# One-core audio tower: spread transfers merged into one, variance on PSUM strips with its root by logarithm and exponential, three orders changed

## The chip, the cores and the metric

The kernel runs on one core of one Trainium2 chip. The metric is the device time of one execution in microseconds (us); lower is better. Engines are named as the profile names them: PE (TensorE matmul), PEld (its weight loads), DVE (VectorE), ACT (ScalarE), POOL (GpSimd) and SP (SyncE, which here only issues DMAs).

## The reference

An input x of 32 batches of 256 tokens with 64 features goes through three layers. All is float32.

```python
# token selection: 204 of 256 tokens of each batch, by score, in falling order
scores = einsum('bnd,d->bn', x, w) + b
top_scores, top_indices = top_k(scores, 204)
h = take_along_axis(x, top_indices[..., None], 1) * sigmoid(top_scores)[..., None]

# attention over the 204 tokens of one batch, one head of 64
z = layernorm(h)
q, k, v = z @ Wq.T + bq, z @ Wk.T + bk, z @ Wv.T + bv
h = h + softmax(q @ k.T / 8) @ v @ Wo.T + bo

# mixture of experts: 8 experts 64 -> 128 -> 64, the best two of each token
xn = layernorm(layernorm(h)) * gamma + beta
top_vals, top_idx = top_k(xn @ Wr + br, 2)
w_full = softmax(top_vals) put at top_idx
h = h + sum over e of w_full[e] * (gelu(xn @ W1[e] + b1[e]) @ W2[e] + b2[e])
```

The layernorm divides by the root of the variance plus 1e-5. Attention masks a row where the first element of q or k is zero.

## The kernel before

**Tiling.** The 32 batches are cut into 8 units of 4 (`UNITS = 8`, `UB = 4`). A unit's activations lie transposed: features on partitions, tokens on the free axis. Two batches share the 128 partitions (64 features each, the two `halves`, index p), and two such pairs with two half-rows of 102 tokens each (G = 4 groups g of Q = 102) stand side by side, so a unit is a tile of 128 x 408. All eight units are in flight in a software pipeline written out by hand: there is one loop over stages s on every engine, in which `unit(s, lag)` says which unit a step works on. An order is thus the order of the lines in each engine's program (PE 970 to 1064, DVE 1283 to 1382, ACT 654 to 745, POOL 474 to 508, SP 362 to 405); engines wait for each other with semaphores.

**One unit's way through the attention stages.** PE makes scores and gathers the chosen rows into H; ACT copies H and squares it (`sq`). The first layernorm's reciprocal root goes like this:

- `variance` (PE, L812) multiplies `sq` by `ones2`, two columns of ones on one half each, in eight passes, so that the variance lies with tokens on 102 partitions and 8 columns.
- `var_eps` (DVE, L1140) adds epsilon, `inverse_std` (POOL, L443) raises to the power -0.5, `turn_std` (PE, L819) transposes to 8 x 102, `copy_stdT` (ACT, L551) copies it out.
- `write_std` (SP, L308) writes the 8 x 102 numbers to HBM, `read_std` (SP, L312) reads them back through `spread` (L303): one DMA for each half of the partitions, which repeats a row of 408 numbers over 64 partitions, into `rbc`.
- `normalise` (DVE, L1146) multiplies the centred H by `rbc` and gives `zT`. PE waits for it with the projections (`project`), `values` and the next unit's centring.

For unit 0 alone, `spread_std0` (PE, L823) spreads the reciprocals by matmul instead of by HBM.

The softmax denominators take a like way: `one_over_den` (DVE: `rden`, `rden_q`, `rden_qk`), transpose, `copy_denT` (ACT, `rdenT`), `write_den`, `read_den` (both on SP, the read through `spread`, into `rdbc`), then POOL's `attn`, and DVE's `residual` (H). The second layernorm (`rstd2`, `rbc2`, giving `uT`) too. SP's queue holds all these in one order, and each issue waits there for its own data.

**Softmax.** `scores` (PE) gives two S tiles of a pair of batches, `row_max` (DVE, `nmax`) their maxima, `softmax` (ACT, `E`) the exponentials with their sums. In `softmax(u, h, [r])` h is the pair and r one of its parts.

**Experts.** `route` (DVE, L1227, in four parts) finds the two best experts, with the softmax of two as a Tanh of half their gap (`gap_tanh`, ACT, L620). The weights `mix` are transposed, written to HBM (`mixd`) and read back by `read_mix` (L269), half a unit's experts at a time: again one DMA for each half of the partitions, 4 x 408 numbers spread over 64 partitions, into one of three buffers `mb`. SP issues the first reads, ACT the later ones between its own activations. The expert stage then runs over 64 units of work (8 units x 8 experts): PE L943 and gelu on ACT (L635) make `hid`, PE L957 multiplies by the second weights, DVE's `weighted` (`ye`, L1273) multiplies by `mb`, POOL adds up (`acc`).

Of the kernel before, what the change touches and what calls it, by code (L numbers as in the profile page):

```python
# [6 lines left out]
def audio_tower_kernel(  # L7
# [35 lines left out]
    B, N, D = x.shape  # L43
# [25 lines left out]
    with ctx:  # L69
# [10 lines left out]
        ones2 = sb("ones2", [P, 2])  # L80
        tie = sb("tie", [P, 3, P])
# [49 lines left out]
        veps = sb("veps", [Q, 2 * G])  # L131
        rstd = sb("rstd", [Q, 2 * G])
        rstdT = sb("rstdT", [2 * G, Q])
# [31 lines left out]
        tanh = sb("tanh", [Q, 2 * G])  # L165
        lean = sb("lean", [Q, 2 * G, NE])
# [17 lines left out]
        c_ps, var_ps, rstdT_ps = PD[3][:, 0, 0:C], PD[3][0:Q, 0, C:C + 2 * G], PD[3][0:2 * G, 0, C:C + Q]  # L184
# [38 lines left out]
        rstdTp_ok, rstdT_ok, rstdd_ok, rb_in, z_ok = sem("rstdTp_ok"), sem("rstdT_ok"), sem("rstdd_ok"), sem("rb_in"), sem("z_ok")  # L223
# [13 lines left out]
        mb_in = [[sem(f"mb_in{i}_{h}") for h in range(2)] for i in range(MB)]  # L237
        TOP = 17
# [9 lines left out]
        K = UNITS * NE  # L248

# [19 lines left out]
        def read_mix(queue, n, half):  # L269
            queue.wait_ge(mixd_ok, 16 * (n + 1))  # L270
            if n >= MB:
                queue.wait_ge(ye_ok, NE * (n - MB + 1))
            e0, e1 = half * NE // 2, (half + 1) * NE // 2
            for i, p in enumerate(halves):
                queue.dma_start(mb[n % MB][p, e0:e1, :].rearrange("p e c -> p (e c)"),
                                mixd[n, i * NE + e0:i * NE + e1, :].rearrange("e c -> (e c)").partition_broadcast(D))\
                    .then_inc(mb_in[n % MB][half], 16)

        @block.sync
        def _(sp):  # L280
# [22 lines left out]
            def spread(dst, line, done):  # L303
                for i, p in enumerate(halves):
                    sp.dma_start(dst[p, :], line[i * G:(i + 1) * G, :].rearrange("g q -> (g q)").partition_broadcast(D))\  # L305
                        .then_inc(done, 16)

            def write_std(u):  # L308
                sp.wait_ge(rstdT_ok, u)
                sp.dma_start(rstdd[u], rstdT[:, :]).then_inc(rstdd_ok, 16)  # L310

            def read_std(u):  # L312
                sp.wait_ge(rstdd_ok, 16 * u)
# [101 lines left out]
        def _(pool):  # L415
# [39 lines left out]
            def scale_out(u):  # L455
                pool.wait_ge(OT_ok, u + 1)
                pool.wait_ge(rd_in, 32 * (u + 1))
# [53 lines left out]
        def _(act):  # L511
# [39 lines left out]
            def copy_stdT(u):  # L551
                act.wait_ge(rstdTp_ok, u + 1)
                if u >= 2:
                    act.wait_ge(rstdd_ok, 16 * (u - 1))
                act.activation(rstdT[:, :], rstdT_ps, ACT.Copy).then_inc(rstdT_ok, 1)
# [64 lines left out]
            def gap_tanh(n):  # L620
                act.wait_ge(top, TOP * n + 13)
                act.activation(tanh[:, :], gap[:, :], ACT.Tanh, scale=0.5).then_inc(tanh_ok, 1)
# [30 lines left out]

            exp_neg(0)
# [6 lines left out]
            for s in range(UNITS):  # L661
# [5 lines left out]
                if s == 1:  # L667
                    act.wait_ge(rstdTp_ok, 1)
# [8 lines left out]
                if (u := unit(s, 1)) is not None:  # L677
                    copy_q(u)
                    copy_k(u)
                    softmax(u, 0, [0])  # L680
                if s >= 1:
                    copy_stdT(s)
                if (u := unit(s, 1)) is not None:
                    softmax(u, 0, [1])
                if (u := unit(s, 2)) is not None:
                    copy_denT(u)
                if (u := unit(s, 3)) is not None:
                    squares2(u)
                if s == UNITS - 1:
                    gap_tanh(0)  # L690
                if (u := unit(s, 2)) is not None:
                    copy_OT(u)
# [4 lines left out]
                if (u := unit(s, 1)) is not None:  # L697
                    softmax(u, 1)
# [49 lines left out]
        def _(pe):  # L748
# [70 lines left out]
            def turn_std(u):  # L819
# [599 lines left out]
```

## Time and profile before

| | |
|---|---|
| median of 2 runs | 263.69 us (262.73 to 264.64) |
| the profiled execution | 265.68 us |
| its span in the profile | 263.5 us |
| PE busy | 232.4 us (88%), 1585 matmuls |
| PEld busy | 130.8 us (50%) |
| DVE busy | 167.6 us (64%) |
| ACT busy | 140.2 us (53%) |
| POOL busy | 119.0 us (45%) |
| DMA | 19795 packets, 27.20 MB, mean 103 GB/s |

The durations used later come from that one profiled execution. Busy shares are means over stages that differ: up to about 139 us the attention pipeline runs, with the first expert work from 126 us on, then the expert stage. The second part of the page cuts the span into 40 slices of 6.6 us; its digits are tenths.

### The profile page before, as it was taken

The page shows a single profiled execution, that of the slowest core. Times are in us where ns is not written, and L with a number is a line of the kernel's source. Part 1 is how long each engine was busy: PE and PEld are TensorE (multiplying, and loading weights), DVE is VectorE, ACT ScalarE, POOL GpSimd, SP SyncE. Part 2 cuts the span into 40 slices and gives each one's busy share as a digit, 9 for nine tenths or more (in the row PEclk, how much of TensorE's full clock was granted, in tenths as well). Part 3 has the DMA queues.
Part 4 walks back from the last instruction along what each step waited for, and adds up shares of the span by engine and source line. Part 5 has one row for each costly group of instructions (what it writes and reads, how often), then busy time and mean ns, then how long its engine had stood idle before and what let it go on. Part 6 is the DMA issues. An engine that isn't in the chain of part 4 may idle for free.

```text
span 263.5 us, 5026 instructions
## 1 busy us (share of the span) xinstructions
PE 232.4 (88%) x1585; PEld 130.8 (50%) x1585; DVE 167.6 (64%) x512; ACT 140.2 (53%) x341; POOL 119.0 (45%) x112
## 2 busy tenths in 40 slices
PE   0679976988979798998889999999999999999992
PEld 0427754666656566675654344434434444443430
DVE  5697595577878878757574348465566628374353
ACT  1311383364837566666467554556464675456650
POOL 2515340433523234333304477648665546646662
PEclk9999997569999999999799999999999999999998
DMA  4256341133222132120256392290748466293911
GB/s 114 38 144 178 83 132 37 60 69 115 68 81 97 37 116 65 34 65 33 63 135 162 69 204 52 74 215 7 182 108 201 118 153 175 50 236 81 212 34 32
DMA packets 19795, 27.20 MB, mean 103 GB/s; under 512 B 5306, under 2 KB 16826, under 8 KB 19770
## 3 DMA queue, kind: packets, MB, share of 16 engines
q10 hardware_dynamic: 6256, 13.50, 21.7%
q1 hardware_dynamic: 13514, 13.38, 18.8%
q8 instruction: 13, 0.21, 0.4%
q14 instruction: 12, 0.10, 0.1%
HBM read 24.89 MB, written 1.98 MB: 102 GB/s over the span
## 4 chain that ended last, share of the span: by engine, by line
PE 60%; DVE 12%; issue 10%; DMA 6%; POOL 4%; SPq 3%; ACT 2%; ACTq 0%; POOLq 0%; DVEq 0%
PE PD L943 17%; PE PD L957 16%; DMA rdbc<-rdend 3%; PE PD L869 3%; PE PD L893 3%; DVE ahead L1127 3%; PE PD L858 3%; SPq L305 2%; PE PD L810 2%; DMA X<-in_x 2%; PE PD L847 2%; DVE nmax L1171 2%; POOL rstd L447 2%; PE PD L903 2%; PE PD L815 2%
## 5 line engine op out<-in xcount | busy, mean ns | idle before, releaser
L1280 DVE SCALAR_TENSOR_TENSOR ye<-PD,b_col,mb 128x408 f32<-128x408 f32 x64 | 40.9, 640 | 47.4 <-PE PD L957 46.2
L635 ACT ACTIVATE hid<-PD,b_eff 128x816 f32<-128x816 f32 x64 | 56.7, 936 | 26.5 <-PE PD L943 25.5
L471 POOL TENSOR_TENSOR acc<-acc,ye 128x408 f32<-128x408 f32 x52 | 54.7, 1052 | 32.6 <-DVE ye L1280 30.1
L943 PE MATMUL PD<-uT,w_g 64*128 64x408 f32 x256 | 53.0, 530 | 0.4 <-ACT hid L635 0.4
L957 PE MATMUL PD<-hid,w_sb 128*64 128x408 f32 x256 | 51.1, 519 | 0.2 <-DVE ye L1280 0.2
L596 ACT ACTIVATE E<-PD,nmax 102x204 f32<-102x204 f32 x64 | 26.6, 422 | 25.0 <-DVE nmax L1171 25.0
L957 PEld LDWEIGHTS PD<-hid,w_sb 128*64 128x64 f32 x256 | 15.5, 136 | 32.0 <-issue 26.6
L943 PEld LDWEIGHTS PD<-uT,w_g 64*128 64x128 f32 x256 | 21.9, 186 | 19.2 <-ACT hid L635 6.1
L447 POOL TENSOR_TENSOR rstd<-veps,neg_half 102x8 f32<-102x8 f32 x8 | 13.1, 1638 | 39.0 <-DVE veps L1144 39.0
L453 POOL TENSOR_TENSOR rstd<-veps,neg_half 102x8 f32<-102x8 f32 x8 | 13.1, 1638 | 31.1 <-DVE veps L1198 19.7
L1171 DVE TENSOR_REDUCE nmax<-PD 102x2 f32<-102x408 f32 x32 | 17.1, 577 | 13.5 <-PE PD L869 13.5
L1127 DVE SCALAR_TENSOR_TENSOR ahead<-srow,score,PD 128x256 bf16<-128x256 f32 x56 | 23.3, 473 | 1.4 <-DMA srow<-scored 1.4
L798 PE MATMUL PD<-pick,X 128*64 128x204 f32 x128 | 16.4, 407 | 1.9 <-DVE pick L1136 1.9
L881 PE MATMUL PD<-ident,E 102*102 102x102 f32 x128 | 14.9, 262 | 2.4 <-ACT ET L606 1.3
L869 PE MATMUL PD<-kT,qT 64*102 64x204 f32 x128 | 16.7, 383 | 0.0
L893 PE MATMUL PD<-ET,v 102*64 102x204 f32 x128 | 15.8, 374 | 0.0
L810 PE MATMUL PD<-H,center 128*128 128x408 f32 x16 | 8.1, 594 | 8.3 <-DVE zT L1154 7.5
L1136 DVE TENSOR_TENSOR pick<-row_no,PD 128x1632 f32<-128x1632 f32 (+1 forms) x10 | 15.1, 1508 | 0.1
L441 POOL TENSOR_TENSOR X<-X,gate 128x512 f32<-128x512 f32 x8 | 8.3, 1042 | 14.7 <-DVE gate L1112 9.2
L881 PEld LDWEIGHTS PD<-ident,E 102*102 102x102 f32 x128 | 12.1, 136 | 5.6 <-ACT E L596 3.8
L606 ACT ACTIVATE ET<-PD 102x816 f32<-102x816 f32 x14 | 11.9, 852 | 3.3 <-PE PD L881 3.3
L471 POOL TENSOR_TENSOR acc<-H,ye 128x408 f32<-128x408 f32 x8 | 8.4, 1048 | 10.7 <-DVE ye L1280 10.7
(153 smaller groups left out, 338.6 us busy)
## 6 DMA issues: line engine op xcount, KB each, us to landing
mb<-mixd ACTq DMA_DIRECT2D x28, 408.0 KB, 5.7
srow<-scored SPq DMA_DIRECT2D x7, 512.0 KB, 3.8
rdbc<-rdend SPq DMA_DIRECT2D x16, 102.0 KB, 2.8
rbc<-rstd2d SPq DMA_DIRECT2D x16, 102.0 KB, 2.8
mb<-mixd SPq DMA_DIRECT2D x4, 408.0 KB, 5.1
X<-in_x ACTq DMA_DIRECT2D x6, 256.0 KB, 2.9
rbc<-rstdd SPq DMA_DIRECT2D x14, 102.0 KB, 2.8
out<-y SPq DMA_DIRECT2D x7, 204.0 KB
```

The costliest lines, as they stand in the source:

```text
L447: pool.tensor_tensor(rstd[:, :], veps[:, :], neg_half[:, :], ALU.pow).then_inc(rstd_ok, 1)
L471: pool.tensor_tensor(acc[n % 4][:, :], H[:, n, :] if e == 0 else acc[n % 4][:, :], ye[k % 4][:, :], ALU.add)\
L596: last = act.activation(E[pr][:, p, qt, :], S_ps[pr][:, p, qt * S:(qt + 1) * S], ACT.Exp, bias=nmax[pr][:, p * R + qt:p * R + qt + 1], sca ...
L635: act.activation(hid[k % 4][:, :, :], hid_ps[k % 2][:, :, 0:C], ACT.Gelu, bias=b1_eff[:, e:e + 1]).then_inc(hid_ok, 1)
L869: last = pe.matmul(S_ps[pr][:, p, qt * S:(qt + 1) * S], qT[halves[p ^ pr], pr, qt * Q:(qt + 1) * Q], kT[halves[p ^ pr], pr, :], start=True ...
L881: last = pe.transpose(ET_ps[:, p, kt * S + qt * Q:kt * S + (qt + 1) * Q], E[pr][:, p, qt, kt * Q:(kt + 1) * Q], ident[0:Q, 0:Q])
L893: last = pe.matmul(OT_ps[halves[p], cols(pr, 0, R)], v[u % 2][:, pr, kt, p, 0:D], ET[pr][:, p, kt * S:(kt + 1) * S], start=(kt == 0), stop ...
L943: last = pe.matmul(hid_ps[k % 2][:, p, 0:C], w1_g[halves[p], e, :], uT[halves[p], n, :], start=True, stop=True)
L957: last = pe.matmul(y_ps[k % 2][halves[p], :], w2_sb[:, e, :], hid[k % 4][:, p, :], start=True, stop=True)
L1127: dve.scalar_tensor_tensor(out=ahead[:, g, :], in0=line, scalar=score[u % 3][:, g:g + 1], in1=order[:, (1 - t) * P:(1 - t) * P + N], op0=A ...
L1171: dve.tensor_reduce(nmax[pr][:, p * R:(p + 1) * R], S_ps[pr][:, p, :].rearrange("q (r s) -> q r s", r=R), AX.X, ALU.max, negate=True).then ...
L1280: dve.scalar_tensor_tensor(out=ye[k % 4][:, :], in0=y_ps[k % 2], scalar=b2_col[:, e:e + 1], in1=mb[n % MB][:, e, :], op0=ALU.add, op1=ALU. ...
```

## The change

**Transfers.** `spread` and `read_mix` issue one DMA for all 128 partitions in place of one for each half. The source is now a three-dimensional pattern: two rows, each repeated 64 times, each 408 (or 1632) numbers long. All waits for them count 16 instead of 32.

**First variance.** `variance` is four matmuls with `ones32` (128 x 32, of which two columns hold ones) as weights and `sq` as the moving side; each writes a strip of 32 partitions of `var_ps`, 128 x 102, in which only partitions 32g and 32g + 1 carry numbers. ACT takes `log_v` (Ln), `veps` (Identity with epsilon as bias) and `root` (Exp of -0.5 times the logarithm) in `root_std`; POOL improves the root with one Newton step of four operations (`mend_a`, `mend_b`, `mend_a`, `rstd`). `var_eps`, `turn_std` and `copy_stdT` go. `write_std` reads the strips in two DMAs of four rows each. `spread_std0` has selecting columns of `ident` as weights. ACT's first table is loaded by a line of its own, and the first `gap_tanh` uses Exp, with three small DVE operations behind it that turn it into the same number.

**Orders.** On PE `variance` stands ahead of `values`, and `scores(u, 1)` ahead of `attend(u, 1)`. On DVE `normalise` stands ahead of `one_over_den`, and `row_max(s - 1, 1)` directly behind `normalise2`. On ACT `root_std` stands ahead of the softmax, and `copy_denT` behind most of it.

The core of the diff:

```diff
         def read_mix(queue, n, half):
...
-            for i, p in enumerate(halves):
-                queue.dma_start(mb[n % MB][p, e0:e1, :].rearrange("p e c -> p (e c)"),
-                                mixd[n, i * NE + e0:i * NE + e1, :].rearrange("e c -> (e c)").partition_broadcast(D))\
-                    .then_inc(mb_in[n % MB][half], 16)
+            rows = mixd[n].rearrange("(p e) c -> p e c", p=2)[:, e0:e1, :].rearrange("p e c -> p (e c)")
+            queue.dma_start(mb[n % MB][:, e0:e1, :].rearrange("p e c -> p (e c)"),
+                            rows[:, None, :].to_broadcast([2, D, NE // 2 * C])).then_inc(mb_in[n % MB][half], 16)
...
             def spread(dst, line, done):
-                for i, p in enumerate(halves):
-                    sp.dma_start(dst[p, :], line[i * G:(i + 1) * G, :].rearrange("g q -> (g q)").partition_broadcast(D))\
-                        .then_inc(done, 16)
+                rows = line.rearrange("(p g) q -> p (g q)", p=2)[:, None, :].to_broadcast([2, D, C])
+                sp.dma_start(dst[:, :], rows).then_inc(done, 16)
 
             def write_std(u):
-                sp.wait_ge(rstdT_ok, u)
-                sp.dma_start(rstdd[u], rstdT[:, :]).then_inc(rstdd_ok, 16)
+                sp.wait_ge(rstd_ok, u + 1)
+                for p in range(2):
+                    sp.dma_start(rstdd[u, p * G:(p + 1) * G, :], rstd[p:P:32, :]).then_inc(rstdd_ok, 16)
...
             def inverse_std(u):
                 pool.wait_ge(veps_ok, u + 1)
-                if u >= 1:
-                    pool.wait_ge(rstdTp_ok, u)
-                pool.tensor_tensor(rstd[:, :], veps[:, :], neg_half[:, :], ALU.pow).then_inc(rstd_ok, 1)
+                pool.wait_ge(root_ok, u + 1)
+                pool.tensor_tensor(mend_a[:, :], veps[:, :], root[:, :], ALU.mult).then_inc(mend_ok, 1)
+                pool.wait_ge(mend_ok, 3 * u + 1)
+                pool.tensor_tensor(mend_b[:, :], mend_a[:, :], root[:, :], ALU.mult).then_inc(mend_ok, 1)
+                pool.wait_ge(mend_ok, 3 * u + 2)
+                pool.tensor_scalar(mend_a[:, :], mend_b[:, :], -0.5, 1.5, ALU.mult, ALU.add).then_inc(mend_ok, 1)
+                pool.wait_ge(mend_ok, 3 * u + 3)
...
+                pool.tensor_tensor(rstd[:, :], mend_a[:, :], root[:, :], ALU.mult).then_inc(rstd_ok, 1)
...
+            def root_std(u):
+                act.wait_ge(varp_ok, u + 1)
+                if u >= 1:
+                    act.wait_ge(rstd_ok, u)
+                act.activation(log_v[:, :], var_ps, ACT.Ln, bias=eps_col[:, 0:1]).then_inc(log_ok, 1)
+                act.activation(veps[:, :], var_ps, ACT.Identity, bias=eps_col[:, 0:1]).then_inc(veps_ok, 1)
+                act.wait_ge(log_ok, u + 1)
+                act.activation(root[:, :], log_v[:, :], ACT.Exp, scale=-0.5).then_inc(root_ok, 1)
...
             def variance(u):
                 pe.wait_ge(sq_ok, u + 1)
                 for g in range(G):
-                    last = pe.matmul(var_ps.rearrange("q (p g) -> q p g", g=G)[:, :, g], sq[:, g * Q:(g + 1) * Q], ones2[:, :],
+                    last = pe.matmul(var_ps[32 * g:32 * (g + 1), :], ones32[:, :], sq[:, g * Q:(g + 1) * Q],
                                      start=True, stop=True)
                 last.then_inc(varp_ok, 1)
...
-                variance(s)
...
-                if s >= 1:
-                    turn_std(s)
+                if (u := unit(s, 1)) is not None:
+                    scores(u, 1)
```

What the engines' programs look like before and after is shown at the places that matter. First, SP's queue in one stage; the names are the destination and source tiles (`rstdd`, `rdend` and `rstd2d` are the lines in HBM; the destination `rbc` stands for both `rbc` and `rbc2`, `rdbc` is the denominators'). Before:

```order
L310 DMA rstdd<-rstdT 8x102
L319 DMA rdend<-rdenT 8x102
L305 DMA rbc<-rstdd 64x408 x2
L305 DMA rdbc<-rdend 64x408 x2
L329 DMA rstd2d<-rstd2T 8x102
L305 DMA rbc<-rstd2d 64x408 x2
```

and with the change:

```order
L320 DMA rstdd<-rstd 4x102 x2
L329 DMA rdend<-rdenT 8x102
L315 DMA rbc<-rstdd 128x1x408
L315 DMA rdbc<-rdend 128x1x408
L339 DMA rstd2d<-rstd2T 8x102
L315 DMA rbc<-rstd2d 128x1x408
```

The order is the same: the read of `rstdd` stands behind the write of `rdend`. Each pair of reads has become one, and the write of `rstdd` two.

ACT's program in the same stage (E and den are the softmax's exponentials and sums, sq the second layernorm's squares, OT the copy of the attention's output). Before:

```order
L586 ACTIVATE kT<-PD,bk_col 128x408
L596 ACTIVATE E,den<-PD,nmax 102x204 x2
L555 ACTIVATE rstdT<-PD 8x102
L596 ACTIVATE E,den<-PD,nmax 102x204 x2
L561 ACTIVATE rdenT<-PD 8x102
L618 ACTIVATE sq<-PD 128x408
L612 ACTIVATE OT<-PD 128x408
L543 ACTIVATE expneg<-score 128x8
L596 ACTIVATE E,den<-PD,nmax 102x204 x4
```

and with the change:

```order
L608 ACTIVATE kT<-PD,bk_col 128x408
L574 ACTIVATE log_v<-PD,eps_col 128x102
L575 ACTIVATE veps<-PD,eps_col 128x102
L577 ACTIVATE root<-log_v 128x102
L618 ACTIVATE E,den<-PD,nmax 102x204 x6
L640 ACTIVATE sq<-PD 128x408
L618 ACTIVATE E,den<-PD,nmax 102x204 x2
L583 ACTIVATE rdenT<-PD 8x102
L634 ACTIVATE OT<-PD 128x408
L562 ACTIVATE expneg<-score 128x8
```

The three functions of the root stand ahead of all E's, and the copy `rdenT`, which stood behind four E's, now stands behind eight and the square.

ACT's program in the expert stage, where it issues the mix transfers between the gelus (`hid`). Before:

```order
L635 ACTIVATE hid<-PD,b_eff 128x816 x2
L275 DMA mb<-mixd 64x1632 x2
L635 ACTIVATE hid<-PD,b_eff 128x816 x2
L275 DMA mb<-mixd 64x1632 x2
```

and with the change:

```order
L660 ACTIVATE hid<-PD,b_eff 128x816 x2
L286 DMA mb<-mixd 128x1x1632
L660 ACTIVATE hid<-PD,b_eff 128x816 x2
L286 DMA mb<-mixd 128x1x1632
```

Nothing has moved; of each half's two DMAs one is left, with 128 rows.

## Rows read from the trace of the kernel before

**Rows 1.** The page: clock in 40 slices of 6.6 us, chain's share by line.

```profile
PEclk9999997569999999999799999999999999999998
...
PE PD L943 17%; PE PD L957 16%; DMA rdbc<-rdend 3%; PE PD L869 3%; PE PD L893 3%; DVE ahead L1127 3%; PE PD L858 3%; SPq L305 2%; PE PD L810 2%; DMA X<-in_x 2%; PE PD L847 2%; DVE nmax L1171 2%; POOL rstd L447 2%; PE PD L903 2%; PE PD L815 2%
```

**Rows 2.** Windows: us, then busy (count) of PE, PEld, DVE, ACT, POOL; PEclk, DMA share, GB/s.

```profile
133.00:134.00 1.00, 1.00 (x14) 0.65 (x10) 0.73 (x2) 0.65 (x3) 0.00 (x0) 1.00 1.05 235
252.00:252.50 0.50, 0.50 (x4) 0.24 (x4) 0.46 (x2) 0.00 (x0) 0.09 (x1) 1.00 0.38 103
93.00:93.50 0.50, 0.50 (x8) 0.34 (x6) 0.50 (x2) 0.00 (x0) 0.50 (x1) 1.00 0.96 369
160.00:258.00 98.00, 97.23 (x544) 41.39 (x540) 55.08 (x162) 56.38 (x83) 60.95 (x58) 1.00 0.53 124
```

**Rows 3.** Waits of DVE: waiter, releaser, us in total, times, longest us.

```profile
DVE ye L1280 <- PE PD L957: 46.2, 26, 3.1
...
DVE ye L1280 <- DMA mb<-mixd: 0.4, 1, 0.4
```

**Rows 4.** Timeline of DVE, zT alone: start us, us, instruction.

```profile
41.05 0.57 DVE L1154 TENSOR_TENSOR zT<-PD,rbc 128x408 f32<-128x408 f32 x1
...
59.15 0.58 DVE L1154 TENSOR_TENSOR zT<-PD,rbc 128x408 f32<-128x408 f32 x1
...
101.02 0.58 DVE L1154 TENSOR_TENSOR zT<-PD,rbc 128x408 f32<-128x408 f32 x1
...
126.01 0.57 DVE L1154 TENSOR_TENSOR zT<-PD,rbc 128x408 f32<-128x408 f32 x1
```

**Rows 5.** Timeline of POOL and DVE around a blocked and a free rden_q.

```profile
86.53 1.04 POOL L460 TENSOR_TENSOR attn<-OT,rdbc 128x408 f32<-128x408 f32 x1
86.69 0.90 DVE L1181 SCALAR_TENSOR_TENSOR rden_q<-v,rden 102x8 f32<-102x8 f32 x1
...
112.92 0.17 DVE L1181 SCALAR_TENSOR_TENSOR rden_q<-v,rden 102x8 f32<-102x8 f32 x1
...
116.72 0.64 DVE L1191 SCALAR_TENSOR_TENSOR H<-H,bo_col,attn 128x408 f32<-128x408 f32 x1
```

**Rows 6.** The page: DMA issues, KB each, us from issue to landing.

```profile
mb<-mixd ACTq DMA_DIRECT2D x28, 408.0 KB, 5.7
...
rbc<-rstdd SPq DMA_DIRECT2D x14, 102.0 KB, 2.8
```

**Rows 7.** Timeline of ACT in the stage of 101 us.

```profile
106.85 0.43 ACT L596 ACTIVATE E<-PD,nmax 102x204 f32<-102x204 f32 x1 [2.16 <-DVE nmax L1171]
...
107.67 0.23 ACT L555 ACTIVATE rstdT<-PD 8x102 f32<-8x102 f32 x1
...
108.62 0.23 ACT L561 ACTIVATE rdenT<-PD 8x102 f32<-8x102 f32 x1
109.27 0.51 ACT L618 ACTIVATE sq<-PD 128x408 f32<-128x408 f32 x1 [0.42 <-PE PD L903]
```

**Rows 8.** Timeline of SP's queue in that stage, and its first mix read.

```profile
107.93 0.27 SPq L310 DMA_DIRECT2D rstdd<-rstdT  x1
108.88 0.27 SPq L319 DMA_DIRECT2D rdend<-rdenT  x1
109.25 1.09 SPq L305 DMA_DIRECT2D rbc<-rstdd  x2
...
130.50 0.60 SPq L275 DMA_DIRECT2D mb<-mixd  x1
```

**Rows 9.** Timeline of PE in that stage: the variance and the transpose.

```profile
104.44 0.80 PE L815 MATMUL PD<-ones,sq 128*102 128x2 f32 x8
...
107.25 0.25 PE L821 MATMUL PD<-ident,rstd 102*8 102x102 f32 x1 [0.31 <-POOL rstd L447]
```

**Rows 10.** The page: a group of POOL, busy us, mean ns, idle before it.

```profile
L447 POOL TENSOR_TENSOR rstd<-veps,neg_half 102x8 f32<-102x8 f32 x8 | 13.1, 1638 | 39.0 <-DVE veps L1144 39.0
```

**Rows 11.** The chain of waits, near its end: start us, us, instruction.

```profile
254.79 0.65 DVE ye L1280
```

More of the change, by code:

```diff
@@ L130, in audio_tower_kernel @@
         sq = sb("sq", [P, C])
-        veps = sb("veps", [Q, 2 * G])
-        rstd = sb("rstd", [Q, 2 * G])
-        rstdT = sb("rstdT", [2 * G, Q])
+        veps = sb("veps", [P, Q])
+        log_v = sb("log_v", [P, Q])
+        root = sb("root", [P, Q])
+        mend_a = sb("mend_a", [P, Q])
+        mend_b = sb("mend_b", [P, Q])
+        rstd = sb("rstd", [P, Q])
+        eps_col = sb("eps_col", [P, 1])
         rbc = sb("rbc", [P, C])
@@ L165, in audio_tower_kernel @@
         tanh = sb("tanh", [Q, 2 * G])
+        one_over = sb("one_over", [Q, 2 * G])
+        share = sb("share", [Q, 2 * G])
         lean = sb("lean", [Q, 2 * G, NE])
@@ L248, in audio_tower_kernel @@
         K = UNITS * NE
+        LN_EXP = 6
         def unit(s, lag):
@@ L621, in gap_tanh @@
                 act.wait_ge(top, TOP * n + 13)
-                act.activation(tanh[:, :], gap[:, :], ACT.Tanh, scale=0.5).then_inc(tanh_ok, 1)
+                if n == 0:
+                    act.activation(tanh[:, :], gap[:, :], ACT.Exp, scale=-1.0).then_inc(tanh_ok, 1)
+                else:
+                    act.activation(tanh[:, :], gap[:, :], ACT.Tanh, scale=0.5).then_inc(tanh_ok, 1)
             def copy_mT(n):
@@ L992, in _ @@
                     project(u)
+                variance(s)
+                if (u := unit(s, 1)) is not None:
                     values(u)
-                variance(s)
                 if (u := unit(s, 1)) is not None:
@@ L1001, in _ @@
                     attend(u, 0)
-                if s >= 1:
-                    turn_std(s)
+                if (u := unit(s, 1)) is not None:
+                    scores(u, 1)
                 if (u := unit(s, 2)) is not None:
@@ L1008, in _ @@
                     centre2(u)
-                if (u := unit(s, 1)) is not None:
-                    scores(u, 1)
                 if (u := unit(s, 3)) is not None:
@@ L1287, in _ @@
             dve.memset(block_mean[halves[1], halves[1]], 1.0 / D)
+            for i, p in enumerate(halves):
+                dve.memset(ones32[p, i:i + 1], 1.0)
             dve.memset(ones2[halves[0], 0:1], 1.0)
@@ L1305, in _ @@
                 one_hot(1, [pr])
-            var_eps(0)
             gate_value(2)
@@ L1315, in _ @@
                     compare(u, 0)
-                if (u := unit(s, 2)) is not None:
-                    one_over_den(u)
                 normalise(s - 1)
@@ L1320, in _ @@
                     compare(u, 1)
+                if (u := unit(s, 2)) is not None:
+                    one_over_den(u)
                 if s == UNITS - 1:
@@ L1325, in _ @@
                 copy_v(s - 1)
-                var_eps(s)
                 if s == UNITS - 1:
@@ L1331, in _ @@
                     normalise2(u)
+                row_max(s - 1, 1)
                 if s == UNITS - 1:
@@ L1339, in _ @@
                     dve.wait_ge(dve_prep, 8)
-                row_max(s - 1, 1)
                 if (u := unit(s, 3)) is not None:
```

74 lines of the change are left out of this document (39 added, 35 removed).

## The prediction, made before the changed kernel ran

> **What bounds the kernel now.** Start with the chain of waits [rows 1]. From about 139 us on it is little but PE's two expert lines, L943 and L957, which hold a third of the span: the expert stage is bound by PE (97.2 of 98 us busy [rows 2]). DVE waits there for PE (46.2 us over the kernel) and for a mix transfer only 0.4 us [rows 3]. Before that stands the attention pipeline, eight stages long, which zT paces. Its starts are at 27.34, 41.05, 59.15, 73.47, 87.74, 101.02, 113.22 and 126.01 us (some of them in [rows 4]): the stages from the third on take 18.1, 14.3, 14.3, 13.3, 12.2 and 12.8 us. The 18.1 ran with half the granted clock (the 5 and 6 of the PEclk line in [rows 1]; a slice is 6.6 us). zT stands in DVE's order behind rden_q, which took 0.90 us instead of the 0.17 of a later stage while POOL's attn ran [rows 5].
>
> Then look at what moves the data. Each of the 16 mix transfers of the expert stage is now two DMAs of 408 KB, and each line of reciprocals (rstd, rden, rstd2) two of 102 KB [rows 6]. While only mix halves move, the 16 DMA engines are busy (share 1.05 at 235 GB/s). While only a store of y moves, the share stays at 0.38 [rows 2]. That is 6 of 16, and 6 is the largest number up to 16 that divides the store's outermost count, 102 rows; 64 rows divide by 16. I read this as: a transfer is dealt out along its outermost count, to as many engines as divide it. This reading carries the forecast.
>
> **The change, part by part.**
>
> *The merged transfers.* One DMA of 128 rows replaces two of 64 (the SP and ACT orders of the section on the change). Its source is no longer one row repeated 64 times, but two rows, each repeated 64 times: outermost count 2. By the reading above it goes to 2 engines instead of 16. The price of a byte on one engine: the best row is 369 GB/s at a share of 0.96, so 369 / (16 x 0.96) = 24.0 GB/s; the worst is the mix rows' 235 / (16 x 1.05) = 14.0 GB/s [rows 2]. With 14 engines out of the way nothing rivals the two, so I take 24 GB/s. A mix half is 2 x 408 KB = 0.836 MB: 0.836 / 48 = 17.4 us, where it now takes 0.836 / 235 = 3.6. At 14 GB/s it is 29.9 us. A line of reciprocals is 0.209 MB: 4.35 us of transfer. Its landing was 2.8 us after the issue, some 0.3 of that transfer, so 2.5 + 4.35 = 6.9 us.
>
> The Trainium skill, page "DMA: Bandwidth & Descriptors", section "Why a DMA increments its semaphore by 16 and not by 1", says the same in words: the number of engines divides the slowest dimension of source and destination both. By that rule, the trace agrees for 102 rows (share 0.38), and no row here shows a source of outermost count 2. The same page's "Rules for kernel authors" speaks for the other outcome: use one transfer of 128 partitions in place of two halves. That is rival B below.
>
> *Mix transfers in the expert stage.* One unit of eight experts takes PE about 14 us (98 us over seven units [rows 2]); two halves on two engines take 34.8. Three buffers and an issue up to a unit ahead keep a second half queued, so the two engines run without pause and become the bound: 16 x 17.4 = 279 us. PE would idle more than half the time; with half the clock a unit is some 27 us of PE, still under 34.8, so the clock changes nothing there.
>
> *The loop of zT.* In the stage that starts at 101.02, rstdT was copied at +6.65 and rdenT at +7.60, and SP issued write_std at +6.91, write_den at +7.86, read_std at +8.23 [rows 7, 8]. SP's order is unchanged: read_std stands behind write_den. But ACT now copies rdenT behind four more E's and a square: 4 x 0.41 + 0.51 later, less the 0.14 of rstdT and 0.35 by which the shorter variance lets scores start sooner. The copy comes at +9.3, write_den at +9.55, read_std at +9.9. It carries read_den, the srow and POOL's attn with it; the early rstd gains nothing from its shorter path, as it waits at SP until then. On two engines: zT 6.9 after the issue, +16.8; and read_den's transfer is queued behind read_std's, 4.35 later, so attn ends at zT + 5.5. residual, ahead of copy_v and row_max on DVE, waits for it: it began 3.5 after zT (116.72 in [rows 5] for a zT at 113.22), now 5.5, so 2.0 more. The stage is 18.8 us.
>
> *zT ahead of one_over_den.* Takes 1.1 to 1.3 us from the path where POOL's attn blocked rden_q [rows 5]. Under the new loop DVE is ready (+12.5) before the transfer lands, so it is worth nothing by itself.
>
> *The first variance.* PE: four products onto 32-row strips instead of eight passes with an output of two columns. Those took 0.80 [rows 9]; between nothing (four at once) and 0.8, I take 0.4. turn_std's 0.25 and the 0.31 waited before it go. ACT: Ln, Identity and Exp of 102 columns replace one copy of 0.23; nearest rows are 0.23 (102 columns) and 0.51 (408), so 0.75, inside the 2.16 us that ACT idles before the first E [rows 7]. If that idle were gone it would cost 0.75 a stage. POOL: four products of 102 columns for a power of 1.64 [rows 10]; attn's 1.05 for 408 columns [rows 5] puts them between 1.05 and 4.2 in all, I take 1.8. Even 4.2 lies under SP's wait for rdenT. DVE: one small op less a stage, three more in route(0). Two writes of four rows (0.27 each) replace one of eight. Exp instead of Tanh and the table load moved ahead cost nothing that a row shows.
>
> *Sum against the profiled execution (265.68 us).* zT of unit 1 at 41.2; second stage 13.4 + 6.9 = 20.3 (half clock, as before); four stages of 18.8; the last 19.9 (routing lengthens it): zT of unit 7 at 156.6. The first mix read was issued 4.5 us after it (130.50 [rows 8]), so 161; 3 more for a fallen clock in some stages, 164. Then 279 of mix, 20 for five lines of reciprocals that share the two engines, 5 for stores that use them too. From the last half's arrival to the end 11 (254.79 to 265.68 [rows 11]). Together 164 + 279 + 20 + 5 + 11 = 479. That execution was 2.0 us above the median of the runs shown (263.69), so 477; rounded, **480 us**.
>
> **The rivals.**
>
> *A (the forecast): two engines.* For it: share 0.38 of a store. Against it: no row shows outer counts that differ between source and destination; the engines could be chosen by the destination's 128 alone. Its own range: with 26 GB/s an engine and shorter stages 410 to 450, with 18 GB/s 164 + 371 + 43 = 578 and clock losses on top, so 410 to 610. Chance 0.80.
>
> *A', two engines, each as slow as in the mix rows:* 16 x 29.9 = 478, in all about 690. For it: the 14 GB/s is of this very kind of packet. Against: there 16 engines read together, and the same engines did 24 elsewhere. Chance 0.06.
>
> *B, sixteen engines (the other side).* The merged DMA moves as fast as two did, and saves an issue (0.5 us). Then a stage is 9.9 + 2.8 + 0.1 = 12.8, under the old mean of 14.0 in stages three to five [rows 4]: -3.6. First zT -0.7 (spread_std0's 16 passes shorter, var_eps gone); second stage, half clock, 16.4 for 18.1: -1.7; sixth 12.8 for 12.2, +0.6; the last +0.6, as route(0, 3) is longer. Sum -4.8: 258.9 from the median. It decides from the point where a merged line lands in under about 4 us. If the fallen clock of 43 to 56 us also goes, another 4 less: 255. Chance 0.14, half of it within 2%.
>
> **How the numbers follow.** A 0.80, A' 0.06, B 0.14. Predicted is A, 480 us. The range 410 to 610 holds nearly all of A and leaves B and A' out: just under 0.8 of the whole. About 2% (5.3 us) is what a measurement of this kernel tells from no change. Slower: A and A', 0.86. B splits into 0.07 faster (a lower clock loss) and 0.07 within 2%.
>
> **What the profile would show.** If A is right: the mix DMAs, 16 of 816 KB, land 18 to 35 us after the issue; the DMA share in the expert stage is near 0.125 at 45 to 50 GB/s; DVE's ye waits for mb for over 150 us in all; PE is busy less than half of the stage and the granted clock there is often 0.5; zT waits for rbc<-rstdd and its starts are 18 to 21 us apart. The variance step is right if ACT's three functions fit before the first E, and rdenT's copy comes last after eight E's. Shares near 1 and landings near 5 us for the mix would make A wrong at once; then zT's starts should be about 13 apart, held by read_std behind write_den, and if they are nearer 12, my step on SP's queue is wrong.

## The result, and the profile after

The changed kernel takes **502.42 us** (median of 11 runs, 499.57 to 504.52); the kernel before took 264.34 us beside it. The ratio is 1.912, with an interval of 1.902 to 1.922 (here and below ratios leave disturbed runs out and medians don't, so the two can differ by some tenths of a per cent up to one). The profiled execution took 502.94 us, with a span of 501.2 us.

The page of the changed kernel: busy times, clock, share of the DMA engines, the chain's shares and the DMA issues.

```profile
PE 290.7 (58%) x1578; PEld 150.3 (30%) x1578; DVE 165.8 (33%) x511; ACT 145.3 (29%) x358; POOL 117.9 (24%) x136
...
PEclk9987978767766775776589769776977777775775
DMA  3531211111101011111111111111121111111110
...
DMA 71%; PE 15%; DVE 5%; issue 4%; ACT 3%; POOL 1%; SPq 1%; ACTq 0%; DVEq 0%; POOLq 0%
DMA mb<-mixd 26%; DMA mixd<-mT 13%; DMA rstd2d<-rstd2T 11%; DMA rbc<-rstd2d 11%; DMA rdend<-rdenT 4%; PE PD L979 4%; DMA rbc<-rstdd 3%; PE PD L824 2%; ACT E L618 1%; PE PD L930 1%; DVE ye L1304 1%; PE PD L903 1%; PE PD L836 1%; PE PD L869 1%; DVE ahead L1150 1%
...
mb<-mixd ACTq DMA_DIRECT2D x14, 816.0 KB
```

The work of the engines is nearly what it was (DVE 165.8 us, before 167.6); the chain that was PE's two expert lines [rows 1] is now DMA for 71% of the span. The DMA line shows mostly ones, that is one or two of sixteen engines, where the mean share of the expert stage was 0.53 [rows 2]. In the chain stand not only the big reads of the mix, but also small writes, mixd (25.5 KB) and rstd2d (3.2 KB).

Windows of the changed kernel, columns as in [rows 2]; the first holds nothing but a mix transfer:

```profile
222.00:224.00 2.00, 2.00 (x14) 0.68 (x10) 0.04 (x1) 0.00 (x0) 0.00 (x0) 1.00 0.12 52
185.00:498.00 313.00, 161.62 (x693) 66.82 (x689) 69.28 (x200) 74.57 (x122) 73.02 (x69) 0.73 0.14 52
```

A share of 0.12 is two engines of sixteen, at 52 GB/s, 26 GB/s each. Over the whole expert stage it stays at 0.14.

DVE's waits, columns as in [rows 3], which had 0.4 us for the mix:

```profile
DVE ye L1304 <- DMA mb<-mixd: 157.9, 13, 15.4
DVE H L1208 <- POOL attn L479: 53.5, 8, 19.4
DVE zT L1171 <- DMA rbc<-rstdd: 34.5, 7, 7.0
DVE uT L1219 <- DMA rbc<-rstd2d: 27.4, 6, 14.1
```

zT starts at 27.60, 44.80, 63.88, 84.03, 107.24, 130.40, 153.90 and 176.87 us; some of the rows, as in [rows 4]:

```profile
84.03 0.58 DVE L1171 TENSOR_TENSOR zT<-PD,rbc 128x408 f32<-128x408 f32 x1 [5.21 <-DMA rbc<-rstdd]
...
107.24 0.58 DVE L1171 TENSOR_TENSOR zT<-PD,rbc 128x408 f32<-128x408 f32 x1 [4.53 <-DMA rbc<-rstdd]
```

Up to 84 us they are 17 to 20 apart, from there on 23. The chain of waits (start us, us, what) shows what holds a stage of 23, and then what holds a unit of the expert stage:

```profile
127.33 0.25 ACT rstd2T L589
127.60 7.12 DMA rstd2d<-rstd2T
134.73 7.31 DMA rbc<-rstd2d
142.07 0.59 DVE uT L1219
...
142.80 1.71 PE PD L925 x2
144.53 0.52 ACT sq L640
145.10 1.54 PE PD L930 x8
146.64 1.44 PE PD L903 x8
148.08 2.92 PE PD L824 x16
151.00 0.28 PE PD L860
151.30 0.26 ACT rstd2T L589
...
370.42 12.10 DMA mixd<-mT
382.54 19.64 DMA mb<-mixd
402.26 0.65 DVE ye L1304
403.05 3.08 PE PD L979 x8
406.13 0.80 PE PD L948 x4
406.95 0.51 ACT mT L653
407.47 12.60 DMA mixd<-mT
```

From one rstd2T to the next are 23.97 us: the write of 3.2 KB takes 7.12, the merged line read back 7.31, and the rest, from uT by way of the next unit's centring, squares, variance and transpose, 9.5. Some of that rest is PE's order: the transpose of rstd2 stands behind other work of PE (1.44 us of transposes of E, 2.92 us of gathering rows) and starts at 151.00, 2.4 us after POOL had rstd2 ready (148.62). The write of 3.2 KB does not take 7 us by itself: in the run with all halves (below) it was issued at 84.37 us and its read at 86.60, 2.2 later. Here it lands when the merged lines issued ahead of it have moved and the engines fall idle, from which I conclude that it stands behind them on the engines that they share. Windows of that stage:

```profile
130.00:134.00 4.00, 2.87 (x18) 1.30 (x18) 2.64 (x12) 0.51 (x1) 0.00 (x0) 0.60 0.14 52
134.00:136.00 2.00, 2.00 (x28) 1.40 (x22) 0.25 (x1) 1.55 (x5) 1.05 (x1) 0.95 0.01 4
142.00:146.00 4.00, 2.60 (x8) 1.41 (x8) 3.49 (x5) 2.40 (x11) 0.00 (x0) 0.50 0.00 0
```

From 142 to 146 us nothing moves at all. So the stage isn't bound by what two engines can carry, but by the loop: each step waits for the one before it, and two of the steps are made long by the two engines.

The same goes on in the expert stage: a mixd write of 25.5 KB takes 12.1 us, as it lands only when the second mix half ahead of it has, and the next unit's reads are issued only then. A unit takes 37.1 us (370.42 to 407.47) where two halves at 52 GB/s need 32.2. Of these 4.9 us the engines are idle for some 2 (their share is 0.00 from 420 to 421 us, for instance); in the rest they carry other transfers, such as the stores of y.

### The profile page after: what moved, and what is told of

Its sections match the earlier page's. It is cut to its first block, busy times and chain, and to the rows that moved or that the text cites. A ratio compares the mean times of both kernels' runs of the same rounds, so it can differ in the third digit from the quotient of the medians.

```text
span 501.2 us, 5022 instructions
## 1 busy us (share of the span) xinstructions
PE 290.7 (58%) x1578; PEld 150.3 (30%) x1578; DVE 165.8 (33%) x511; ACT 145.3 (29%) x358; POOL 117.9 (24%) x136
## 4 chain that ended last, share of the span: by engine, by line
DMA 71%; PE 15%; DVE 5%; issue 4%; ACT 3%; POOL 1%; SPq 1%; ACTq 0%; DVEq 0%; POOLq 0%
DMA mb<-mixd 26%; DMA mixd<-mT 13%; DMA rstd2d<-rstd2T 11%; DMA rbc<-rstd2d 11%; DMA rdend<-rdenT 4%; PE PD L979 4%; DMA rbc<-rstdd 3%; PE PD L824 2%; ACT E L618 1%; PE PD L930 1%; DVE ye L1304 1%; PE PD L903 1%; PE PD L836 1%; PE PD L869 1%; DVE ahead L1150 1%
## 5 line engine op out<-in xcount | busy, mean ns | idle before, releaser
L979 PE MATMUL PD<-hid,w_sb 128*64 128x408 f32 x256 | 70.7, 681 | 115.6 <-DVE ye L1304 105.1
L1304 DVE SCALAR_TENSOR_TENSOR ye<-PD,b_col,mb 128x408 f32<-128x408 f32 x64 | 40.2, 639 | 182.9 <-DMA mb<-mixd 157.9
L979 PEld LDWEIGHTS PD<-hid,w_sb 128*64 128x64 f32 x256 | 19.3, 168 | 156.8 <-issue 139.6
L965 PE MATMUL PD<-uT,w_g 64*128 64x408 f32 x256 | 63.8, 623 | 0.0
L965 PEld LDWEIGHTS PD<-uT,w_g 64*128 64x128 f32 x256 | 26.7, 229 | 27.2 <-issue 14.5
L925 PE MATMUL PD<-H,center 128*128 128x408 f32 x16 | 10.8, 772 | 41.1 <-DVE uT L1219 41.1
L479 POOL TENSOR_TENSOR attn<-OT,rdbc 128x408 f32<-128x408 f32 x8 | 8.4, 1047 | 96.6 <-issue 86.1
L836 PE MATMUL PD<-H,center 128*128 128x408 f32 x16 | 13.5, 946 | 24.5 <-DVE zT L1171 23.7
L472 POOL TENSOR_TENSOR rstd<-veps,neg_half 102x8 f32<-102x8 f32 x8 | 13.1, 1642 | 46.5 <-DVE veps L1215 46.5
L824 PE MATMUL PD<-pick,X 128*64 128x204 f32 x128 | 21.2, 497 | 4.8 <-DVE pick L1159 3.4
L1208 DVE SCALAR_TENSOR_TENSOR H<-H,bo_col,attn 128x408 f32<-128x408 f32 x8 | 5.9, 740 | 53.5 <-POOL attn L479 53.5
L1171 DVE TENSOR_TENSOR zT<-PD,rbc 128x408 f32<-128x408 f32 x8 | 4.7, 582 | 34.5 <-DMA rbc<-rstdd 34.5
```

What stands on the lines that cost most here:

```text
L824: last = pe.matmul(hT_ps[halves[p], cols(pr, 0, R)], X[:, u * UB + b, t * D:(t + 1) * D], pick[u % 2][:, b * T + t, :], start=(t == 0), st ...
L836: pe.matmul(c_ps, center[:, :], H[:, u, :], start=True, stop=True).then_inc(cp_ok, 1)
L925: pe.matmul(c2_ps, center[:, :], H[:, u, :], start=True, stop=True).then_inc(c2p_ok, 1)
L965: last = pe.matmul(hid_ps[k % 2][:, p, 0:C], w1_g[halves[p], e, :], uT[halves[p], n, :], start=True, stop=True)
L979: last = pe.matmul(y_ps[k % 2][halves[p], :], w2_sb[:, e, :], hid[k % 4][:, p, :], start=True, stop=True)
L1304: dve.scalar_tensor_tensor(out=ye[k % 4][:, :], in0=y_ps[k % 2], scalar=b2_col[:, e:e + 1], in1=mb[n % MB][:, e, :], op0=ALU.add, op1=ALU. ...
```

## The experiments

All are compared with runs of the kernel before on the same chip (medians 263.3 to 265.3 us).

**All transfers in halves.** Undoes the merging, keeps the rest of the change.

```diff
-                rows = line.rearrange("(p g) q -> p (g q)", p=2)[:, None, :].to_broadcast([2, D, C])
-                sp.dma_start(dst[:, :], rows).then_inc(done, 16)
+                for i, p in enumerate(halves):
+                    sp.dma_start(dst[p, :], line[i * G:(i + 1) * G, :].rearrange("g q -> (g q)").partition_broadcast(D))\
+                        .then_inc(done, 16)
```

(the same in `read_mix`, and the waits at 32)

> The changed kernel with both kinds of transfer put back to one DMA for each half of the partitions (waits at 32); variance, root and orders stay changed. Theory (the whole loss is the merged transfers, which run on two DMA engines): 259 us, 255 to 264, DMA landings of the mix near 5.7 us, zT starts about 13 us apart. Rival (the new variance and the new orders cost on their own, hidden behind the transfers in the changed kernel): over 268 us.

Measured: 265.15 us (12 runs, 261.6 to 271.8), before 263.92. The loss of 238 us is gone, so it is the merging. The rest of the change brings nothing that these runs can tell, and not the 5 us forecast for it in the prediction's case of sixteen engines: the medians are 1.2 us apart (no interval is on record here; the run with one row repeated, below, keeps the rest of the change too and has one). zT of the last unit starts at 126.28 us, before at 126.01, although from 41 to 60 us this profile had a granted clock of 0.92 and the one of before 0.64.

**The kernel before with the transfers merged,** and nothing else.

> The kernel before with the two kinds of transfer merged and nothing else. Theory: it is as slow as the changed kernel, 480 to 510 us (mix transfers 16 x 17 to 20 us behind a pipeline whose zT starts are 18 to 23 us apart). Rival (part of the loss is in the variance or the orders): below 470 us.

Measured: 492.95 us (2 runs), ratio 1.868 (1.854 to 1.882). Merging alone costs 229 of the 238 us. The other 9 are the pipeline's, so with merged lines the rest of the change costs time: here the last zT starts at 166.91 us, in the changed kernel at 176.87.

**Only the mix in halves, and only the lines in halves.** Each takes one half of the edit above.

> The changed kernel with the mix transfers alone in halves; the lines of reciprocals stay merged. Theory: zT of the last unit stays near 177 us as in the changed kernel, and the expert stage is PE's again, about 139 us from there (265.7 less 126.0 of the kernel before): 316 us, up to 330 if the merged lines of the last units hold up PE. If the lines' merging cost little and the mix were all of the loss: under 290 us.

> The changed kernel with the lines of reciprocals alone in halves; the mix transfers stay merged. Theory: zT of the last unit near 123 us, first mix read near 128, then 16 transfers of 17 to 19 us and 11 to the end: 411 to 445 us. The two single effects together (this one less 259, and the mix halves' run less 259) should give about the whole loss of 243 us; a sum well above it would mean that the two share their wait.

Measured: 345.02 us with merged lines alone (344.52 and 345.52), 430.39 us with merged mix alone (426.97 and 433.82). Over the run with all halves that is 79.9 and 165.2 us, together 245 for a loss of 237, so the two share little of their wait. The first was 15 us above its expectation. Its last zT starts at 176.31 us, as expected, but from there to the end of the span (342.7) are 166 us, where the kernel before has 137: the clock is lower at first (0.75 from 176 to 210 us, 0.95 from 126 to 160 before), and the merged lines of the last units hold up the first experts too (from 176 us on uT waits 12.5 us for its line and H 20.2 us behind attn; from 126 us on in the kernel before 0.8 and 3.4).

**The outermost count.** The mix as one DMA of 128 rows with outermost counts 4 and 8 in place of 2.

```diff
-            rows = mixd[n].rearrange("(p e) c -> p e c", p=2)[:, e0:e1, :].rearrange("p e c -> p (e c)")
...
-                            rows[:, None, :].to_broadcast([2, D, NE // 2 * C])).then_inc(mb_in[n % MB][half], 16)
+            rows = mixd[n].rearrange("(p e) c -> p (e c)", p=4)
...
+                            rows[:, None, :].to_broadcast([4, P // 4, NE // 2 * C])).then_inc(mb_in[n % MB][half], 16)
```

(for 8, rows of two units in the same way, each repeated 16 times; the first unit keeps 4)

> The lines of reciprocals in halves; the mix transfers stay one DMA of 128 rows, but the source has an outermost count of 4 (four groups of four rows of mixd, each repeated 32 times) in place of 2. Same bytes, same packets; which expert's row lands on which partition is changed. Theory (the outermost count of the source sets the number of engines): four engines, half the time of a transfer, 8.3 to 9 us in place of 16.6 to 17.9; 16 of them are 139 us, about what PE needs, so with start (135), stores and writes in between and end the kernel takes 285 to 305 us. Rival (a merged DMA with a repeated row in the middle is slow by itself, whatever the outermost count): 430 us as with count 2.

> As the run with count 4, with an outermost count of 8 (rows of two units, each group repeated 16 times; the first unit 4). Theory: eight engines, 4.2 to 4.5 us a transfer, PE bounds the expert stage again: 265 to 275 us. Rival: 430 us.

And both kinds of transfer with one row repeated 128 times:

```diff
-                sp.dma_start(dst[:, :], rows).then_inc(done, 16)
+                sp.dma_start(dst[:, :], line[0:G, :].rearrange("g q -> (g q)").partition_broadcast(P)).then_inc(done, 16)
```

> The changed kernel with both kinds of transfer as one DMA of 128 rows whose source is one row repeated 128 times; the second half of the partitions gets the first half's numbers. It keeps everything of the change but the outermost count 2. Theory: 16 engines, landings as with halves, and the time of the run with all halves (265.15 us) or up to 4 us less, since SP issues 0.5 us less ahead of each read: 261 to 266 us. Rival (one DMA in place of two, or waits at 16, costs by itself): over 275 us.

| outermost count of the mix source | median us | DMA share and GB/s while a mix transfer runs |
|---|---|---|
| 2 (lines in halves) | 430.39 (2 runs) | 0.13, 52 |
| 4 (lines in halves) | 336.74 (2 runs) | 0.25, 65 to 104 |
| 8 (lines in halves) | 303.68 (2 runs: 299.60, 307.76) | 0.50, 124 |
| 128 (lines too) | 263.76 (11 runs) | 1.05, 418 |

Windows of the counts 4, 8 and 128, and the mix row on the page of the last run:

```profile
200.00:202.00 2.00, 1.94 (x18) 1.23 (x16) 1.92 (x8) 1.35 (x2) 1.63 (x2) 1.00 0.25 104
207.00:228.00 21.00, 13.18 (x61) 4.67 (x59) 6.75 (x23) 6.84 (x10) 7.82 (x8) 0.76 0.28 89
209.00:216.00 7.00, 5.09 (x27) 1.95 (x25) 2.42 (x10) 2.02 (x3) 2.09 (x2) 1.00 0.25 65
```

```profile
200.00:202.00 2.00, 2.00 (x6) 0.78 (x6) 1.93 (x9) 0.72 (x2) 1.05 (x1) 0.50 0.50 124
203.00:212.00 9.00, 9.00 (x54) 4.16 (x52) 2.73 (x5) 3.82 (x5) 5.19 (x6) 0.87 0.04 8
```

```profile
233.00:234.00 1.00, 1.00 (x7) 0.55 (x8) 0.00 (x0) 0.13 (x1) 0.86 (x2) 1.00 1.05 418
```

```profile
mb<-mixd ACTq DMA_DIRECT2D x14, 816.0 KB, 4.0
```

The share is the outermost count over 16 for 2, 4 and 8, and all sixteen for 128, with the bytes of a transfer and its packet size unchanged. This shows the cause. The Trainium skill, page "DMA: Bandwidth & Descriptors", section "Why a DMA increments its semaphore by 16 and not by 1", says that a DMA goes to as many engines as the largest number up to 16 that divides the slowest dimension of both its sides; the trace agrees, with 0.12, 0.25 and 0.50. One DMA in place of two is not slow by itself: 263.76 us against 263.29 (ratio 1.003, 0.996 to 1.011). The kernel isn't faster either, though the mix transfer is: 418 GB/s where two halves moved at 235 [rows 2], and landing after 4.0 us in place of 5.6 (the run with all halves). DVE had waited only 0.4 us for it before [rows 3], so that buys nothing.

The two middle runs were slower than expected, by 32 us over the upper end for count 4 and 29 for count 8. The expectation had two things wrong. First, it let an engine keep its 26 GB/s. With count 4 the rate was 104 GB/s in one stretch and 65 in another at the same share, so a pair of transfers moved from 207 to past 228 us, at 89 GB/s in the mean with all else that moved, where 104 GB/s would have needed 16.1 us; with count 8 it was 124 GB/s, 15.5 an engine. Why the rate falls stays open. Second, it let transfers run without pause. With count 8 next to nothing moves from 203 to 212 us; with count 4 the pause at 229 to 231 us is some 2.5 us. ACT issues the reads of a unit behind the gelu of the expert just before it, and ACT runs only one or two experts ahead of DVE. In the run with count 4 the first read of a unit was issued at 205.83, 230.51, 258.84 and 283.79 us, 25 to 28 apart:

```profile
205.83 0.52 ACTq L286 DMA_DIRECT2D mb<-mixd  x1
...
230.51 0.53 ACTq L286 DMA_DIRECT2D mb<-mixd  x1
```

That a read issued sooner would take these pauses away was not tried.

**Why the rest of the change brings nothing.** In the run with all halves, ACT and SP in the stage of 84.79 us:

```profile
93.14 0.51 ACT L642 ACTIVATE sq<-PD 128x408 f32<-128x408 f32 x1
93.55 0.42 ACT L620 ACTIVATE E<-PD,nmax 102x204 f32<-102x204 f32 x1
...
94.36 0.23 ACT L585 ACTIVATE rdenT<-PD 8x102 f32<-8x102 f32 x1
```

```profile
91.12 1.08 SPq L322 DMA_DIRECT2D rstdd<-rstd  x2
94.61 0.28 SPq L331 DMA_DIRECT2D rdend<-rdenT  x1
94.99 1.15 SPq L316 DMA_DIRECT2D rbc<-rstdd  x2
```

The write of rstd is issued 6.3 us after zT, sooner than the 6.91 of the kernel before [rows 8], but read_std goes at +10.2, since it stands behind write_den, and that behind ACT's late copy. zT waits 8.6 us for its line over the kernel; before it waited for none. Two edits take this away, on ACT and on SP:

```diff
+                if (u := unit(s, 2)) is not None:
+                    copy_denT(u)
                 if (u := unit(s, 3)) is not None:
                     squares2(u)
                 if (u := unit(s, 1)) is not None:
                     softmax(u, 1, [1])
                 if (u := unit(s, 2)) is not None:
-                    copy_denT(u)
                     copy_OT(u)
```

> The changed kernel with all halves, and on ACT copy_denT put ahead of squares2 and the last two E's. In the run with all halves the transposed denominators were ready at 92.4 us and copied at 94.36, write_den was issued at 94.61 and read_std, behind it on SP, at 94.99, and zT waited for it (8.6 us over the kernel). Theory (SP's queue passes ACT's late copy on to zT): the copy comes 1.4 us sooner, that wait goes nearly, 8 us less: 257 us. Rival (another engine is ready no sooner, or the later square costs the same): 263 to 266 us.

```diff
-                if (u := unit(s, 2)) is not None:
-                    write_den(u)
                 if s >= 1:
                     read_std(s)
+                if (u := unit(s, 2)) is not None:
+                    write_den(u)
```

> The changed kernel with all halves, and on SP read_std ahead of write_den, so that the first variance's line waits for nothing of the denominators. rstd was written at 91.12 us, read back at 94.99 in the run with all halves. Theory: read_std is issued near 93.5, zT waits no more for it, 8 us less in all: 257 us, the same as with copy_denT early, since both take away the same wait. Rival (write_den stuck behind read_std delays the denominators and attn instead): 263 to 268 us.

And both together:

> The changed kernel with all halves, copy_denT early on ACT and read_std ahead of write_den on SP together. Theory (both take away the same wait of zT for its line; with copy_denT early alone 3.5 us of it were left, with read_std first none): 257.5 to 261 us, at most 3.5 us less than with copy_denT early alone (261.0). Rival (the gains add: 2.5 and 1 us): near 260 too, so the waits in the profile tell the two apart: by the theory zT waits for no line, and what is left lies at v and at H behind attn. It would beat the kernel before with zT first (258.08 us) only if the new variance were worth something.

Measured: with the copy early 261.0 us, ratio 0.994 (0.988 to 1.000); with read_std first 262.48, ratio 1.007 (1.002 to 1.012); with both 263.04, ratio 0.987 (0.981 to 0.994) on a chip where the kernel before took 265.26. None of the three medians reached what was expected (257, 257, and 257.5 to 261). zT's wait falls from 8.6 to 3.5 us with the first edit, to 1.5 with the second and to 1.4 with both. Where read_std goes first, DVE's residual waits instead (first row: all halves; second: read_std first):

```profile
DVE H L1210 <- POOL attn L481: 4.4, 3, 1.8
```

```profile
DVE H L1210 <- POOL attn L481: 8.1, 5, 1.9
```

With read_std first alone, the rival of its expectation (write_den stuck behind read_std) is not the reason, though 262.48 us lies just under its 263 to 268: rdenT is copied at 92.53 us and read_den issued at 94.54, 2.0 later, with all halves 1.9 (94.36 and 96.23). The denominators are as late as they were, behind ACT's late copy, and only zT no longer waits with them. With both edits the rival does act. read_den is issued 3.95 us after the copy (92.70 and 96.65) where the copy early alone had 1.84 (87.80 and 89.64), and H waits 8.4 us in all. There the queue passes the wait from one line to the other. The intervals of the copy alone and of both edits overlap; whether the gains add stays open.

**The kernel before with zT ahead of one_over_den.** One of the three orders of the change, alone:

```diff
-                if (u := unit(s, 2)) is not None:
-                    one_over_den(u)
                 normalise(s - 1)
                 if (u := unit(s, -1)) is not None:
                     compare(u, 1)
+                if (u := unit(s, 2)) is not None:
+                    one_over_den(u)
```

> The kernel before with one edit: normalise (and the second compare) stand ahead of one_over_den on DVE. Theory of the prediction: where POOL's attn blocked rden_q, 1.1 to 1.3 us were lost ahead of zT in a stage, in some of eight: 259 to 262 us. Rival (the denominators then come later, SP's write_den and read_std with them, and it cancels): 263 to 266 us.

Measured: 258.08 us (6 runs, 254.66 to 264.54), before 263.5; ratio 0.979 (0.969 to 0.990): a gain of 1 to 3%, with the lowest median of all runs here. Its zT starts at 26.92, 40.10, 52.35, 65.38, 78.41, 90.65, 103.01 and 116.32 us, so the pipeline is 9.7 us shorter than in the profile of the kernel before. In that one a rden_q behind POOL's attn [rows 5] stood ahead of zT in four stages; here rden_q follows it and mostly takes 0.17 us. From the start of rden to that of zT were 0.52, 1.29, 1.33, 1.29, 1.09 and 0.54 us there, 6.1 in all. The other 3.6 I put down to the fallen clock (0.64 from 41 to 60 us there, 1.00 here), which is an estimate. This profile has no such stretch:

```profile
PEclk9999999999999999999999999999999999999997
```

The rival, that later denominators would cancel the gain, is refuted: here ACT copies rdenT behind four E's, and zT waits for its line only once, for 1.3 us.

**row_max ahead of normalise2,** with the transfers merged. It tests what makes a stage 23 us.

```diff
-                if (u := unit(s, 4)) is not None:
-                    normalise2(u)
                 row_max(s - 1, 1)
+                if (u := unit(s, 4)) is not None:
+                    normalise2(u)
```

> The changed kernel, transfers still merged, with row_max(s - 1, 1) ahead of normalise2 on DVE. In its trace uT waited 2.66 us for the merged rstd2 line at 118.57 us, the second nmax came behind it at 119.07, the last E's at 119.73, rdenT at 121.76, read_std at 122.82, zT at 130.40. Theory (this wait, which the prediction left out of the loop of zT, is passed on through nmax, E, rdenT and SP): rdenT comes 3.2 us sooner, but SP stands at srow until 118.74, since the scores' small write waits behind the merged transfers, so read_std comes near 121.1: 1.7 us less in each of the stages from the fourth, 494 us in all. Rival (the two busy DMA engines set the loop, three lines of 6.5 us a stage, whatever stands on DVE): 500 to 504 us and stages still 23 us.

Measured: 501.72 us (3 runs), the same as the changed kernel; zT starts still 23 us apart (108.96, 132.64, 155.87). My theory fell. The second nmax did come sooner, but the squares, ahead of the last E's on ACT, then waited for the centring on PE, and that for uT:

```profile
122.69 0.51 ACT L640 ACTIVATE sq<-PD 128x408 f32<-128x408 f32 x1 [3.88 <-PE PD L925]
...
123.91 0.23 ACT L583 ACTIVATE rdenT<-PD 8x102 f32<-8x102 f32 x1
```

```profile
120.95 1.70 PE L925 MATMUL PD<-H,center 128*128 128x408 f32 x2 [2.83 <-DVE uT L1219]
```

So the stage is set by the loop through uT that the chain above shows, with its write and read on two engines, not by this place in DVE's order. The expectation's rival, three lines that keep the two engines busy, forecast the right time for another reason: the engines are idle in part of each stage (0.00 from 142 to 146 us in the changed kernel). A run with the rstd2 line alone in halves, which would show the loop by itself, was not made.

## Why the prediction was right

The forecast was 480 us, its own sum for the profiled execution 479; that one took 502.9. By its steps:

- **Two engines** (the reading that carried the forecast): right. Share 0.12 in the changed kernel, and 0.25 and 0.50 at counts 4 and 8. The case of sixteen engines did not come.
- **24 GB/s an engine:** right for two engines, 8% low. It was 26, so a half needs 16.1 us, not 17.4. The rival with 14 GB/s an engine fell.
- **"The two engines run without pause":** not quite. A unit took 37.1 us for 34.8 forecast. The mixd write waits on the same engines, its reads are issued behind it (some 2 us of idle engines a unit), and other transfers share the engines: 4.9 us a unit over the two halves, against the 2.6 that the faster transfers gave back. From the first mix read (181.92 us) to the end it was 321.0 us; the sum had 279 + 20 + 5 + 11 = 315. That it came this near is in part luck: at the measured rate the 16 transfers take 257 us, 22 less than forecast, and everything else took 64, 28 more than its 36.
- **"The loop of zT. The stage is 18.8 us":** this is the term that was mis-sized. The four stages forecast at 18.8 took 20.2, 23.2, 23.2 and 23.5 us, 14.8 more in all, and the last 23.0 for 19.9. rdenT's copy did come behind all eight E's, but in the stage of 107.24 us at +14.5 and not at +9.3. Residual's wait for attn was in the sum (2.0); what it left out is the third merged line, rstd2: its write stands behind the first two (7.1 us), its read is 7.3, uT waited 2.66 us for it ahead of the second row_max, and uT of one unit must come before the centring of the next. This loop is longer than zT's. zT of unit 1 was 3.6 us late (44.80 for 41.2) and the second stage 1.2 short (19.1 for 20.3). The sum had 3 us more for a fallen clock, and the first mix read came at 181.92 us instead of 164: 18 of the 24 us by which the sum was short.
- **"A unit is some 27 us of PE, still under 34.8, so the clock changes nothing there":** right. The clock fell (mean 0.73 in the expert stage), PE was busy for 161.6 of 313 us, and DVE waited 157.9 us for the mix. "Less than half" of the stage was a little too low: it was 52%.
- **The case of sixteen engines, 258.9 us:** this was too low. With all halves it was 265.15 us, with one row for 128 partitions 263.76. Its step on SP's queue was right (read_std forecast at +9.9, seen at +10.2), but from its issue to zT are 3.4 us, not 2.9, so the stages between zT at 57.10, 70.68, 84.79 and 98.35 are 13.6 to 14.1 instead of 12.8, and the last is 14.6 (111.72 to 126.28) instead of 13.4. The first took 17.4 instead of 13.7 and the next 12.9 instead of 16.4, which cancel. The granted clock was 0.58 from 40 to 44 us; why else the first is so long stays open.
- **"zT ahead of one_over_den ... is worth nothing by itself":** in keeping with the changed kernel, where zT waits for its line in all seven stages (34.5 us). In the kernel before it is worth 1 to 3%.
- **The variance:** its three functions on ACT fit before the first E (2.27 us of wait are left there at 115.53 us) and the four POOL products took 1.73 us (113.41 to 115.14), for 1.8 forecast. No run takes it alone, so its own worth isn't shown; together with the orders it neither gained nor lost once the transfers were off the two engines (ratio 1.003, 0.996 to 1.011).

The stages of the variance on POOL, changed kernel:

```profile
113.41 0.40 POOL L456 TENSOR_TENSOR mend_a<-veps,root 128x102 f32<-128x102 f32 x1 [0.88 <-ACT root L577]
...
114.38 0.28 POOL L460 TENSOR_SCALAR mend_a<-mend_b 128x102 f32<-128x102 f32 x1
114.74 0.40 POOL L466 TENSOR_TENSOR rstd<-mend_a,root 128x102 f32<-128x102 f32 x1
```

## What to carry to other kernels

Before two DMAs are merged, look at the outermost count of the source that results: with two rows repeated, a large transfer ran on two of sixteen engines here, and the DMA share of a window in which only it moves shows this at once. When transfers slow down, sum each loop with all of its reads and writes, the small ones too: here a write of 3 KB took as long as the transfers ahead of it. When a queue carries two lines, a change of their order may only move the wait, as it did here; the edit with the lowest time took a stalled instruction from in front of the one that everybody waits for.

## What had not been expected of the hardware

- Small writes land behind large reads on shared engines: 3.2 KB in 7.1 us and 25.5 KB in 12.1 us, where the former took 2.2 with the halves.
- How many engines work does not by itself set what each of them moves. With the 6.5 KB packets of the mix it was 26 GB/s an engine with two (52 in all), 16 to 26 with four (65 to 104), 15.5 with eight (124), and with sixteen 15 where two DMAs repeat a row 64 times each (235 [rows 2]) but 26 where one repeats a row 128 times (418). Why stays open.
- The four POOL products of 102 columns took 0.28 to 0.40 us each, where attn's 408 columns took 1.05.
